# Two halves' sums in one block of column tiles, and VectorE for the first tiles

## The edit

On TensorE the small product (`l0_ksum`) and the sums of the first half move from the second half of a body to the head of the next, where they stand in front of the sums of the second half and the second half's `ksum`. The first half's `ksum` stays in the second half of the body, now behind two steps of the first layer's product. In the last bodies (t >= 125) chunks 3 to 5 are issued ahead of `ksum`, and ScalarE's copy of psZ moves behind chunks 3 and 4. For t = -6 to -2, VectorE also makes the first layer's arguments, which GpSimd made. The diff:

```diff
@@ -51,11 +51,15 @@
 
 
 def exp_first(t):
-    return starts(t) and t != -2
+    return starts(t) and t != -1
 
 
 def past(t):
     return isinstance(t, int) and t >= TILES
+
+
+def drains(t):
+    return isinstance(t, int) and t + 3 >= TILES
 
 
 def pos(n):
@@ -380,7 +384,7 @@
                 pe.wait_ge(exp_done, (i + 1) * CHUNKS)
                 if h == 0 and pos(t):
                     pe.wait_ge(part_step, 4 * t)
-                if h == 0 and not live(t + 2):
+                if h == 0 and not live(t + 3):
                     pe.wait_ge(ks_copied, TILES)
                 for fa in range(FA):
                     for ul in range(GU):
@@ -511,6 +515,10 @@
                             for c in cs:
                                 arg_chunk(n, c, h, s)
 
+                    def product(c0, c1):
+                        if live(T):
+                            l0_product(T, c0, c1)
+
                     def last_chunks():
                         chunks(7)
                         if live(T):
@@ -529,11 +537,17 @@
                         group_ready(t, s)
                     chunks(0, 1, 2)
                     if h == 0:
+                        if live(t + 2):
+                            l0_ksum(t + 2, t - 1)
                         if live(t - 1):
+                            sums(t - 1, 0, (e + 2) % 4)
                             sums(t - 1, 1, (e + 3) % 4)
+                        if drains(t):
+                            chunks(3, 4, 5)
                         if live(t - 2):
                             ksum(t - 2, 1, s, (e + 1) % 4)
-                        chunks(3, 4, 5)
+                        if not drains(t):
+                            chunks(3, 4, 5)
                         if live(T):
                             l0_transpose(T, 0)
                             l0_transpose(T, 1)
@@ -558,10 +572,9 @@
                         if live(T):
                             l0_product(T, 4, 5)
                     else:
-                        if live(t + 2):
-                            l0_ksum(t + 2, t)
-                        if live(t):
-                            sums(t, 0, (e + 3) % 4)
+                        product(5, 7)
+                        if drains(t):
+                            chunks(3, 4, 5)
                         if ends(t):
                             spread(t - 1, 1)
                             ksum(t - 1, 0, 1 - s, (e + 1) % 4)
@@ -569,9 +582,8 @@
                         elif live(t - 1):
                             ksum(t - 1, 0, 1 - s, (e + 1) % 4)
                             spread(t - 1, 1)
-                        chunks(3, 4, 5)
-                        if live(T):
-                            l0_product(T, 5, 7)
+                        if not drains(t):
+                            chunks(3, 4, 5)
                         chunks(6)
                         if live(T):
                             l0_product(T, 7, 9)
@@ -662,9 +674,11 @@
                     if h == 0:
                         if live(t + 2):
                             q_cast(t + 2, s, 0)
-                        if live(t - 2) and not past(t):
+                        if live(t - 2) and not past(t) and not drains(t):
                             z_copy(t - 2, s)
                         chunks(3, 4)
+                        if live(t - 2) and not past(t) and drains(t):
+                            z_copy(t - 2, s)
                         if live(T):
                             chunk_copy(T, 0)
                             chunk_copy(T, 1)
@@ -766,8 +780,6 @@
                     products0(t + 5, 1 - s)
                 if live(t):
                     build_v(t, s)
-                if starts(t) and live(t + 5):
-                    args0(t + 5, 1 - s)
                 if live(t + 2):
                     q_diff(t + 2, s, 0)
                 if s == 1 and live(t + 3):
@@ -778,7 +790,9 @@
                     weight0(t + 4, s)
                 if s == 0 and live(t + 4):
                     a_rows(t + 4, 1)
-                if live(t + 5) and not starts(t):
+                if starts(t) and not exp_first(t):
+                    pool.wait_ge(y0_done, t + 5)
+                if live(t + 5) and not exp_first(t):
                     args0(t + 5, 1 - s)
 
             def between(t):
@@ -843,6 +857,17 @@
                 dve.wait_ge(norm0_done, T + 1)
                 v.tensor_tensor(a3, a3, s0[:, s, 2].unsqueeze(1).to_broadcast((P, F, F)), ALU.mult).then_inc(y0_done, 1)
 
+            def args0(T, s):
+                dve.wait_ge(small0, T + 1)
+                if pos(T - 1):
+                    dve.wait_ge(misc_done, MISC * (T - 2) + 4)
+                a3 = arg0[:, s].rearrange("p (g f) -> p g f", f=F)
+                v.tensor_tensor(a3, s0[:, s, 0].unsqueeze(2).to_broadcast((P, F, F)),
+                                s0[:, s, 1].unsqueeze(1).to_broadcast((P, F, F)), ALU.mult).then_inc(prod0, 1)
+                dve.wait_ge(prod0, T + 1)
+                dve.wait_ge(max_step, 2 * T + 2)
+                v.tensor_tensor(a3, a3, m0[:].unsqueeze(2).to_broadcast((P, F, F)), ALU.subtract).then_inc(arg0_done, 1)
+
             def q_product(T):
 
                 if pos(T):
@@ -895,8 +920,8 @@
                 r = live(t - 1)
                 if r:
                     reciprocal(t - 1)
-                if live(t + 1):
-                    ks_copy(t + 1)
+                if live(t + 2):
+                    ks_copy(t + 2)
                 if live(t - 2) and past(t):
                     z_copy(t - 2, s)
                 if r:
@@ -906,6 +931,8 @@
                     q_max(t + 2)
                 if live(t + 5):
                     max0(t + 5, 1 - s)
+                if exp_first(t) and t < -3 and live(t + 5):
+                    args0(t + 5, 1 - s)
                 if s == 0 and live(t + 4):
                     a_bounds(t + 4)
                 if live(t + 4):
@@ -913,10 +940,13 @@
                     recip0(t + 4)
                 if starts(t) and live(t + 4):
                     weight0(t + 4, s)
+                if exp_first(t) and t >= -3:
+                    q_product(t + 3)
+                    args0(t + 5, 1 - s)
                 if r:
                     normalise(t - 1, 1, 0, 2 * (1 - s) + 1)
                     normalise(t - 1, 1, 1, 2 * (1 - s) + 1)
-                if live(t + 3):
+                if live(t + 3) and not exp_first(t):
                     q_product(t + 3)
 
             def between(t):
```

## What the kernel has to compute

```python
def _cin(inputs, params):
    res = inputs
    outs = []
    for wq, wk, wv, cw in params:
        x0_wk = inputs * wk
        x0_wv = inputs * wv
        xi_wq = res * wq
        phi = jnp.einsum('bfk,bgk->bkfg', x0_wk, xi_wq)
        alpha = jax.nn.softmax(phi, axis=2)
        x = alpha * jnp.transpose(x0_wv, (0, 2, 1))[:, :, :, None]
        x = x.reshape(Bb, Kk, -1)
        out = jnp.einsum('bkc,cj->bjk', x, cw[0])
        outs.append(out)
        res = out
    cat = jnp.concatenate(outs, axis=1)
    return cat.sum(axis=-1)
```

## Baseline

| what | before |
|---|---|
| time, median of 3 | 2548.01 us |
| the profiled execution, and its span | 2548.07 us, span 2546.3 us |
| TensorE busy, share of the span | 2491.9 us, 98% |
| GpSimd; VectorE; ScalarE busy | 2101.8 us, 83%; 2045.9 us, 80%; 1786.1 us, 70% |
| TensorE busy in 1200 to 1400 us | 200.00 us |
| TensorE busy in 0 to 20, 20 to 40, 40 to 60, 60 to 80 us | 0.00, 13.49, 13.43, 15.33 us |
| TensorE busy in 2400 to 2440 us | 35.01 us |
| one Exp of a chunk (line 602), mean | 516 ns |
| the two first normalisations (line 880) of one body in the middle | start 1246.07 us, 4.38 us |
| the small product (line 458), then 40 sum matmuls, 40 of ksum, 12 of the spread, 3 chunks, in the chain of waits from 1249.89 us | 0.23, 1.69, 1.35 + 0.34, 0.62, 0.65 us |

### Its profile

The page is one execution under the profiler, slowest core; times in us unless marked ns, Lnnn a source line. Parts: engine busy times, 40 slices in busy tenths (PEclk is TensorE's granted clock), DMA queues, the critical chain, the costliest instruction groups (busy, mean ns, idle before and its releaser), DMA issues.

```text
span 2546.3 us, 105619 instructions
## 1 busy us (share of the span) xinstructions
PE 2491.9 (98%) x35456; PEld 2042.7 (80%) x35456; DVE 2045.9 (80%) x2451; ACT 1786.1 (70%) x4223; POOL 2101.8 (83%) x1729
## 2 busy tenths in 40 slices
PE   4999999999999999999999999999999999999899
PEld 3788888888888888888888888888888888888599
DVE  6788888888888888888888888888888888888720
ACT  2777777777777777777777777777777777777522
POOL 7889898988898898989898898989898889888100
PEclk8999999999999999999999999999999999999999
DMA  4422222222222222222222222222222222223395
GB/s 136 124 62 60 62 53 67 54 61 59 61 60 59 61 59 63 52 68 54 60 60 61 60 58 61 58 64 52 67 54 60 60 61 61 58 62 99 68 231 108
DMA packets 420895, 178.20 MB, mean 70 GB/s; under 512 B 343152, under 2 KB 419952, under 8 KB 420080
## 3 DMA queue, kind: packets, MB, share of 16 engines
q1 hardware_dynamic: 420848, 177.55, 30.5%
HBM read 96.59 MB, written 80.77 MB: 70 GB/s over the span
## 4 chain that ended last, share of the span: by engine, by line
PE 95%; DVE 2%; POOL 1%; ACT 1%; SPq 1%; DMA 0%; issue 0%; DVEq 0%; POOLq 0%
PE psM L447 23%; PE psA L369 20%; PE psS L387 18%; PE psZ L418 13%; PE psB L401 6%; PE psZ L439 4%; PE psZ L423 3%; PE psM L439 3%; PE psM L473 2%; PE psA L473 1%; PE psS L458 1%; PE psA L488 1%; ACT E L602 0%; SPq L314 0%; POOL arg L730 0%; DMA arg<-z_dram 0%
## 5 line engine op out<-in xcount | busy, mean ns | idle before, releaser
L602 ACT ACTIVATE E<-psA 128x400 f32<-128x400 f32 x2560 | 1171.4, 516 | 376.4 <-PE psA L369 375.9
L880 DVE TENSOR_TENSOR E<-E,psB 128x2000 f32<-128x2000 f32 x512 | 1119.6, 2228 | 104.1 <-PE psB L401 102.1
L447 PE MATMUL psM<-cw_sb,y0T 124*128 124x200 f32 (+1 forms) x3328 | 741.3, 343 | 0.0
L369 PE MATMUL psA<-q_st,a_diag 128*128 128x200 bf16 x5120 | 689.1, 253 | 9.9 <-ACT E L602 7.5
L369 PEld LDWEIGHTS psA<-q_st,a_diag 128*128 128x128 bf16 x5120 | 495.1, 120 | 155.7 <-issue 84.3
L447 PEld LDWEIGHTS psM<-cw_sb,y0T 124*128 124x128 f32 (+1 forms) x3328 | 532.7, 191 | 14.1
L387 PE MATMUL psS<-E,ones_f 128*32 128x200 f32 x10240 | 484.2, 334 | 0.8 <-ACT E L602 0.8
L760 POOL TENSOR_TENSOR arg<-arg,s 128x1600 f32<-128x1600 f32 x124 | 452.0, 3645 | 9.7
L758 POOL TENSOR_TENSOR arg<-arg,rec 128x1600 f32<-128x1600 f32 x124 | 357.2, 2881 | 70.2 <-DVE rec L837 70.2
L418 PE MATMUL psZ<-E,v_st 128*32 128x200 f32 x8192 | 393.5, 333 | 0.0
L387 PEld LDWEIGHTS psS<-E,ones_f 128*32 128x32 f32 x10240 | 308.3, 110 | 101.2 <-ACT E L602 1.0
(11 more groups left out here) (56 smaller groups left out, 2474.9 us busy)
## 6 DMA issues: line engine op xcount, KB each, us to landing
q_st<-q_parts SPq DMA_DIRECT2D x256, 200.0 KB, 3.6
a_diag<-a_parts SPq DMA_DIRECT2D x2048, 3.8 KB
q_parts<-q_out SPq DMA_DIRECT2D x128, 250.0 KB, 2.0
E<-z_dram SPq DMA_DIRECT2D x64, 250.0 KB, 9.7
q_parts<-q_out SPq DMA_DIRECT2D x128, 100.0 KB, 2.0
z_dram<-zS SPq DMA_DIRECT2D x512, 25.0 KB, 1.5
out<-ks SPq DMA_DIRECT2D x512, 0.8 KB
z_dram<-zS SPq DMA_DIRECT2D x512, 12.5 KB, 1.4
```

The lines of the kernel that those rows point to most:

```text
L369: mm = nc.tensor.matmul(psA[:, bank, j * G:(j + 1) * G], a_diag[:, s, u, :, fa], q_st[:, s, u, :], start=True, stop=True)
L447: mm = nc.tensor.matmul(psM[:, 0:J], y0T[0:n, c, :], cw0_sb[0:n, c, :], start=i == 0, stop=i == NCH0 - 1)
L602: nc.scalar.activation(E[:, e, c // 2, (c % 2) * 2 * G:(c % 2 + 1) * 2 * G], psA[:, ARG_BANK[c], 0:2 * G], ACT.Exp).then_inc(exp_done, 1)
L880: v.tensor_tensor(x, x, psB[:, :, p * G:(p + 1) * G].unsqueeze(1).to_broadcast((P, FA, 2, G)), ALU.mult).then_inc(norm_done, 1)
```

## On the chip

The edit cost 29.1% of the run time.

The kernel after takes 3290.12 us (median of 4 runs, 3287.28 to 3294.59) against 2548.20 us. The ratio is 1.2913, with a 95% interval of 1.2894 to 1.2932. The forecast was 2560 us.

What follows compares the result with a forecast made beforehand. The prediction took TensorE, busy 98% of the span, as the bound: 2548 + 31 (chunk 6's wait) - 12 (start) - 4 (last bodies) = 2563, shaded to 2560 us, range 2526 to 2578.

Steps and rivals of the forecast that it cites:

- is worth nothing: Inside a body no work is removed; regrouping TensorE's column-tile blocks from 3.5 and 3.8 us to 5.5 and 1.7 gains nothing.
- is tight but fits: Second column-tile block's new place: VectorE ends the first normalisation at 1250.45, TensorE asks at about 1250.6, so no wait.
- Chunk 6 behind chunks 3, 4, 5: TensorE, second half of a body: chunk 6 waits for chunk 3's Exp, 0.25 us times 123 bodies, +31 us.
- up to 0.4 with the restart: Upper end for chunk 6's wait in each body: 0.23 us, up to 0.4 us including TensorE's restart.
- Two blocks of column tiles: Entering column tiles costs TensorE about 0.15 us; two such blocks a body before and after, so no change.
- Start and last bodies: Start: VectorE makes arguments faster than GpSimd, 12 us saved; last bodies: chunks ahead of the block hide Exps, 4 us saved.

## Afterwards

### Why the prediction was wrong

**The main cause.** The change moved VectorE's copy of ks (the small product's result) one tile ahead of its store: it copies tile t + 2 in body t, while the store of tile t + 1 is issued in the same body, behind 18 loads in SyncE's queue, and there is one ks buffer. VectorE waited for that DMA 4.55 us a body (577.9 us in 127 waits) with the normalisation behind it in program order. TensorE then waited 478.2 us in all ahead of the first half's `ksum`, and ran part of the work behind each wait at a granted clock down to 0.50 (1.2 GHz). With a second ks buffer and nothing else altered the kernel took 2616.50 us instead of 3290.12; with the store put ahead of the loads, 2621.69 us; with such a wait alone put into the kernel before, 3360.72 us.

**The failed step: the new order inside a body "is worth nothing", and the second block's new place "is tight but fits".** The prediction costed the new places on TensorE alone, and took VectorE's normalisation from the trace of before, where it ended at 1250.45 us just ahead of the 1250.6 us at which TensorE would ask. It did not follow the moved small product to its consumer. The description of the change was wrong at this very point: only the sums of the first half move to the head of the next body. The small product keeps its tile, t + 2, and goes from the second half of body t to the head of the same body t, half a body earlier. That forced VectorE's copy in body t from tile t + 1 to tile t + 2. A small product of tile t + 1 at that head would have kept the copy where it was; this was not tried. The copy's wait, for the store of the tile before, had slack in the kernel before. There the store was issued from 1248.32 to 1250.00 us, with an estimated landing at 1252.0, and needed by the copy a body later, at about 1245.20 + 18.4 = 1263.6 us: 11.6 us of slack. For the copy of the same body, at 1245.20 us, the same store comes 6.8 us too late. The merged block makes VectorE ready an estimated 1.9 us later (the small product and one more block of sums, 0.23 + 1.69 us), which leaves 4.9 us; two waits in the middle are 4.55 and 4.96 us. The 6.8 us were to be had from the trace of before.

**The half clock was not in the sum.** The prediction had no term for a slower TensorE. Behind the wait of 4.27 us, `ksum`, the spread and the first four chunks take 2.90 + 0.67 + 1.11 + 1.42 = 6.1 us in the kernel after. With two ks buffers `ksum`, the spread and the same chunks, with their wait for the Exp, take 1.56 + 0.34 + 0.62 + 1.27 = 3.8 us. From the end of the matmuls ahead of this wait to the same point a body later it is 25.6 us (1240.87 to 1266.49), 6.6 us more than the 19.0 us with two buffers: 4.27 us idle and 2.3 us slow matmuls. The next wait, of 3.86 us, was followed by a smaller drop (32 matmuls of `ksum` in 1.98 us and not 2.90). Over the whole run TensorE's idle time ahead of `ksum` is 478.2 us against 2.4 us with two buffers, and its busy time for the same instructions 2739.0 us against 2530.7 us. So of the 676 us between these two spans some 476 us are idle time and some 208 us slower matmuls; waits for Exps shrank by some 12 us (38.0 to 25.6).

**Chunk 6 behind chunks 3, 4, 5: right in mechanism, too small.** Two steps of the first layer's product no longer stand between these chunks, so chunk 6 must wait for chunk 3's Exp. The prediction took 0.25 us a body, +31 us. With one step of the product put between chunks 5 and 6, on top of the second ks buffer, the kernel fell from 2616.50 to 2572.79 us, 0.36 us a body. The term was mis-sized because the wait is 0.25 us, as forecast, but the first chunk behind it takes 0.37 us and not 0.17 us; the prediction named that as "up to 0.4 with the restart" and took the lower end. Wait and restart together are 0.45 us, of which 0.09 us stays when one step stands between (the chunk behind it takes 0.26 us). In the kernel after, TensorE waits longer elsewhere and this term cannot be read from its total.

**Two blocks of column tiles, "worth nothing": a small miss.** The prediction expected no cost from regrouping the work on column tiles, as a body has two such blocks before and after (it put the second block of before at 3.8 us; the chain of waits adds up to 3.6 us, 0.23 + 1.69 + 1.35 + 0.34). With two ks buffers and the extra step in place the body is still 0.26 us longer than before. The chain shows 1.55 us instead of 1.35 us for the 32 matmuls of the first `ksum`, now behind a product step. It also shows 0.26 instead of 0.17 us for a chunk behind a step and 0.04 us more for the small product, against 0.10 us less for the sums. That adds to 0.23 us. The Trainium skill, "TensorEngine Tiling (Array Packing)", section "Key Properties", says that switching the tiling mode drains TensorE. The 0.20 us ahead of `ksum` agree; that an f32 product ahead makes the switch dearer than bf16 chunks do (0.15 us in the prediction) was only argued and not tried alone.

**Start and last bodies: 16 us forecast, some 7 us found.** In the traces with two ks buffers and of before, the first spread starts at 76.31 us instead of 84.17, so the start gave 7.9 us where 12 were taken. The three chunks that the prediction called the first, at 65.27 us, are the second three; they start at 53.30 us, 12.0 us earlier, and the true first three at 51.97 instead of 60.99 us. From these second three to the first spread it is then 23.0 us against 18.9: TensorE waits 1.44 us for a first-layer operation of VectorE and 1.14 and 0.70 us for Exps, where before it waits for none of them. The last bodies gave nothing. One of them is 17.1 us long (2453.59 to 2470.68, spread to spread) against 16.6 us before (2386.26 to 2402.82), and from the last such spread to the end it is 128.2 us against 127.2. The chunks put ahead of `ksum` did not hide their Exps: TensorE's waits for Exps in that body are 1.47 us against 1.30, and a wait of 0.66 us for the normalisation is new. With two ks buffers the spans differ by 68.5 us (2614.8 against 2546.3); split at the first and the last of these spreads, that is 7.9 us less, 75.3 us more in the 127 bodies between, 0.593 us each, and 1.0 us more at the end.

### What to carry to other kernels

When an operation moves from one body of a software pipeline to another, follow its result through every buffer to the last reader and count, for each single buffer, how many bodies lie between a write and the read or store that frees it; a store that had 11.6 us of slack is 6.8 us late when its buffer is wanted one body of 18.4 us earlier. A 0.2 us copy that waits for a DMA costs what stands behind it in its engine's program, so put stores that free a buffer ahead of long runs of loads, or give the buffer a twin. And on a TensorE that was never idle, price an idle stretch with the slow matmuls behind it, here some 208 us on 476 us.

### What the runs showed of the hardware

Behind a wait of TensorE of 4.27 us the granted clock was 0.50 for 3.0 us and 0.55 for the 3.1 us after that, and 1.00 again only then. Behind the next one, of 3.86 us, it was 0.67 and 0.77 over stretches of the same length. In the kernel with two ks buffers a wait of 0.25 us in each body of 19.0 us left the clock at 1.00 over 1200 to 1400 us.

Sixteen loads of 3.8 KB each held SyncE's queue for 7.17 us, 0.45 us for one. The four stores of ks behind them, of 0.8 KB each, took 1.80 us to issue and 2.04 us more to land.
